# Token stage of an audio tower: loops unrolled, a sum moved into the products, square roots in two groups, 24 unread products ahead

## The edit

The loops are unrolled into orders written out by hand for ScalarE and VectorE. The polynomial is no longer squared by ScalarE: a row of ones in the signals and of 0.3 in the interpolation matrix shifts x, and VectorE makes 4 y + (y - 1)^2 from the interpolation and ScalarE's square. `kw` is not formed: the transform takes polynomial and Gaussian as two products accumulated in one bank, eight products a unit, over four banks. The magnitudes go in four chunks, roots of chunks 0 and 1 ahead of the seventh and eighth unit's end and of 2 and 3 behind; the set-up work of VectorE stands in one piece ahead of the maxima of chunks 2 and 3. The mirrored half of `hid` is copied by GpSimd. The four transfers of signals and the main pack are issued without waits between them, and TensorE makes 24 products of the constant matrix with itself, which nobody reads, before the first interpolation.

```diff
+TOK_ACT = ("K0 K1 K2 P0 K3 P1 K4 P2 K5 P3 K6 P4 S0 S1 K7 P5 T0 P6 T1 P7 A0 X0 S2 S3 A1 X1 T2 T3 A2 X2 A3 X3 "
+           "L0 L1 L2 L3").split()
+TOK_DVE = ("Q0 Q1 Q2 W0 Q3 W1 Q4 W2 Q5 W3 Q6 W4 M0 H0 M1 H1 Q7 W5 U0 G0 W6 U1 G1 W7 N0 N1 set-up M2 H2 M3 H3 "
+           "U2 G2 U3 G3 N2 N3 F0 F1 F2 F3").split()
...
-                    sp.dma_start(win[:, a:b], windows[:, a:b]).then_inc(win_loaded, 16)
-                    sp.wait_ge(win_loaded, 16 * (c + 1))
+                    sp.dma_start(win[:, a:b], windows[:, a:b]).then_inc(win_loaded[c], 16)
                 sp.dma_start(main[:, :], main_pack[:, :]).then_inc(main_loaded, 16)
...
+                def transform(u):
+                    pe.wait_ge(poly_ready, u + 1)
+                    pe.wait_ge(gauss_ready, u + 1)
+                    wait(pe, parts_ready, u - 3)
+                    for half in range(2):
+                        for pair in range(2):
+                            c = pair * LP + half * HP
+                            o = (half * 2 + pair) * 128
+                            for x in (poly, gauss):
+                                mm = nc.tensor.matmul(psD[u % 4][0:HP, o:o + 128], x[u % 2][:, c:c + HP], t("dft"),
+                                                      start=x is poly, stop=x is gauss)
+                    mm.then_inc(dft_ready, 1)
+
+                for n in range(24):
+                    nc.tensor.matmul(psD[n % 4][:, 0:128], t("dft"), t("dft"), start=True, stop=True)
                 interpolate(0)
-                bodies(pe, body)
+                interpolate(1)
+                for u in range(NQ):
+                    transform(u)
+                    if u + 2 < NQ:
+                        interpolate(u + 2)
                 setup_work["tensor"](pe)
...
+                def kernels(u):
+                    s = u % 2
+                    act.wait_ge(interp_ready, u + 1)
+                    wait(act, poly_ready, u - 1)
+                    f(sq[s][:, :], psI[s][:, 0:QF], ACT.Square, bias=t("b_gauss")).then_inc(square_ready, 1)
+                    act.wait_ge(square_ready, u + 1)
+                    wait(act, dft_ready, u - 1)
+                    f(gauss[s][:, :], sq[s][:, :], ACT.Exp, scale=-0.5).then_inc(gauss_ready, 1)
...
+                work = {"K": kernels, "P": squares, "S": magnitudes, "T": masks, "A": distances, "X": exponentials,
+                        "L": logarithms}
+                for name in TOK_ACT:
+                    work[name[0]](int(name[1]))
                 setup_work["scalar"](act)
...
+                def polynomials(u):
+                    s = u % 2
+                    dve.wait_ge(square_ready, u + 1)
+                    wait(dve, dft_ready, u - 1)
+                    stt(out=poly[s][:, :], in0=psI[s][:, 0:QF], scalar=4.0, in1=sq[s][:, :], op0=ALU.mult,
+                        op1=ALU.add).then_inc(poly_ready, 1)
...
+                work = {"Q": polynomials, "W": powers, "M": maxima, "H": thresholds, "U": kept, "G": gaps, "N": least,
+                        "F": finals}
+                for name in TOK_DVE:
+                    if name == "set-up":
+                        for piece in setup_work["vector"]:
+                            piece(dve)
+                    else:
+                        work[name[0]](int(name[1]))
+
+            @block.gpsimd
+            def _(pool):
+                for c in range(CHUNKS):
+                    pool.wait_ge(half_ready, c + 1)
+                    wait(pool, hid_ready, c)
+                    h = hidden(c)
+                    nc.gpsimd.tensor_copy(h[:, :, NBIN:D], h[:, :, NBIN - 2:0:-1]).then_inc(hid_ready, 1)
```

More of the change, by code:

```diff
@@ L55, in columns @@
     return out, at
-TOK_COLS, TOK_W = columns([("interp", 128), ("dft", 128), ("b_gauss", 1), ("b_poly", 1)])
+TOK_COLS, TOK_W = columns([("interp", 128), ("dft", 128), ("b_gauss", 1)])
 MAIN_COLS, MAIN_W = columns([
@@ L152, in tokens @@
         tok = sb("tok", [128, TOK_W], st)
-        win = sb("win", [2 * TAPS, NQ * QF], st)
+        win = sb("win", [2 * TAPS + 1, NQ * QF], st)
         power = sb("power", [HP, NT * NBIN], st)
[L155 to L158, removed]
+        sq, poly, gauss = ([sb(f"{n}{s}", [128, QF], st) for s in range(2)] for n in ("sq", "poly", "gauss"))
@@ L159, in tokens @@
         parts2 = [sb(f"parts2_{s}", [HP, 512], st) for s in range(2)]
[L160 to L164, removed]
+        CHUNKS = 4
+        CW, CT = NT * NBIN // CHUNKS, NT // CHUNKS
+        mag, d, e = (sb(n, [HP, NT * NBIN], st) for n in ("mag", "d", "e"))
         mx = sb("mx", [HP, NT], st)
         psI = [bank(f"psI{s}", st) for s in range(2)]
-        psD = [bank(f"psD{s}", st) for s in range(2)]
@@ L169, in tokens @@
[L169 to L176, removed]
@@ L177, in tokens @@
-        vec_step = sem("tok_vec_step")
+        psD = [bank(f"psD{s}", st) for s in range(4)]
+        tok_loaded = sem("tok_loaded")
+        win_loaded = [sem(f"win_loaded{c}") for c in range(4)]
+        interp_ready, square_ready, poly_ready, gauss_ready, dft_ready, parts_ready, power_ready = (
+            sem(n) for n in ("interp_ready", "square_ready", "poly_ready", "gauss_ready", "dft_ready", "parts_ready",
+                             "power_ready"))
+        mag_ready, top_ready, over_ready, mask_ready, kept_ready, gap_ready, gap_abs, exp_ready, least_ready, log_ready, \
+            half_ready, hid_ready = (sem("tok_" + n) for n in (
+                "mag_ready", "top_ready", "over_ready", "mask_ready", "kept_ready", "gap_ready", "gap_abs", "exp_ready",
+                "least_ready", "log_ready", "half_ready", "hid_ready"))
@@ L181, in t, with wait, span, view @@
             return tok[0:rows, at:at + width]
+        def wait(eng, signal, count):
+            if count > 0:
+                eng.wait_ge(signal, count)
+        def span(c):
+            return slice(c * CW, (c + 1) * CW)
+        def view(x, c):
+            return x[:, span(c)].rearrange("p (t f) -> p t f", f=NBIN)
+        def top(c):
+            return mx[:, c * CT:(c + 1) * CT].rearrange("p (t a) -> p t a", a=1).broadcast_to([HP, CT, NBIN])
+        def hidden(c):
+            return hid[:, c * CT * D:(c + 1) * CT * D].rearrange("p (t f) -> p t f", f=D)
         with nc.Block() as block:
@@ L194, in _ @@
             def _(pe):
-                pe.sem_inc(interp_ready, 2)
-                pe.sem_inc(dft_ready, 2)
                 pe.wait_ge(tok_loaded, 16)
[L199 to L219, removed]
@@ L221, in _, with interpolate @@
-                interpolate(0)
-                bodies(pe, body)
+                def interpolate(u):
+                    if u % 2 == 0:
+                        pe.wait_ge(win_loaded[u // 2], 16)
+                    wait(pe, square_ready, u - 1)
+                    wait(pe, poly_ready, u - 1)
+                    nc.tensor.matmul(psI[u % 2][:, 0:QF], t("interp", 2 * TAPS + 1), win[:, u * QF:(u + 1) * QF],
+                                     start=True, stop=True).then_inc(interp_ready, 1)
@@ L226, in _ @@
             def _(act):
-                for x in (poly_ready, square_ready, gauss_ready, parts_ready):
-                    act.sem_inc(x, 2)
+                f = nc.scalar.activation
                 act.wait_ge(tok_loaded, 16)
[L231 to L254, removed]
-                def magnitudes(c):
-                    a, b = c * CW, (c + 1) * CW
-                    act.wait_ge(power_ready, ready((c + 1) * NQ // 2 - 1))
-                    nc.scalar.activation(mag[:, a:b], power[:, a:b], ACT.Sqrt).then_inc(mag_ready, 1)
@@ L261, in _ @@
[L261 to L266, removed]
+                f(table[0:1, :], t("b_gauss", 1), ACT.Exp)
+                def kernels(u):
[6 more added lines that the diff above has]
+                    f(gauss[s][:, :], sq[s][:, :], ACT.Exp, scale=-0.5).then_inc(gauss_ready, 1)
@@ L267, in _, with squares, masks @@
+                def squares(u):
+                    act.wait_ge(dft_ready, u + 1)
+                    wait(act, power_ready, u - 1)
+                    f(parts2[u % 2][:, :], psD[u % 4][0:HP, :], ACT.Square).then_inc(parts_ready, 1)
+                def magnitudes(c):
+                    act.wait_ge(power_ready, 2 * c + 2)
+                    f(mag[:, span(c)], power[:, span(c)], ACT.Sqrt).then_inc(mag_ready, 1)
+                def masks(c):
                     act.wait_ge(over_ready, c + 1)
-                    nc.scalar.activation(e[:, a:b], d[:, a:b], ACT.Tanh, scale=0.5).then_inc(mask_ready, 1)
@@ L269, in _, with distances, exponentials @@
-                for c in range(2):
-                    a, b = c * CW, (c + 1) * CW
+                    f(e[:, span(c)], d[:, span(c)], ACT.Tanh, scale=0.5).then_inc(mask_ready, 1)
+                def distances(c):
                     act.wait_ge(gap_ready, c + 1)
-                    nc.scalar.activation(power[:, a:b], d[:, a:b], ACT.Abs).then_inc(gap_abs, 1)
```

(101 more changed lines are left out.)

## The program it belongs to

```python
interp = cubic_interpolate_1d(signal, 0.25)        # 4 points per sample
windows = interp[:, idx]                           # windows of 64 points, step 64
kw = 0.5 * (windows + 1.3) ** 2 + 0.5 * jnp.exp(-0.5 * (windows - 0.7) ** 2)
M = jnp.abs(jnp.fft.fft(kw, axis=-1))
Mmax = jnp.max(M, axis=-1, keepdims=True)
Mt = M * jax.nn.sigmoid(M - 0.12 * Mmax)
h = soft_minimum(Mt, 0.9 * Mmax, 1.0)              # -log(exp(-a) + exp(-b))
h = h + attention(layernorm(h))
h = h + experts(layernorm(h))
```

## Baseline

| what | us |
|---|---|
| device time, median of 3 (lowest, highest) | 439.13 (435.25, 440.02) |
| time of the profiled execution | 434.47 |
| its span | 432.7 |
| PE, DVE, ACT, POOL busy in the span | 351.0, 306.2, 272.4, 164.3 |
| PE busy from 16 to 26 us (granted clock 1.00) | 10.00 of 10 |
| token stage: first product, last transform, last write of `hid` | 6.08, 29.78, 53.73 |
| set-up work on DVE in the stage | 29.53 to 31.06 and 44.16 to 49.78 |
| one table load of ACT | 1.28 |
| granted clock from 34 to 62 us, by stretches | 0.67, then 0.50 |

### Its profile

How to read it: one execution, slowest core, us unless ns; L and a number is a source line. 1 busy time by engine, 2 the same in 40 slices (tenths; PEclk the granted TensorE clock), 3 DMA queues, 4 the chain that set the end, 5 groups by cost and what they waited for, 6 DMA issues and landing times. The chain is left out here.

```text
span 432.7 us, 6896 instructions
## 1 busy us (share of the span) xinstructions
PE 351.0 (81%) x2310; PEld 207.7 (48%) x2310; DVE 306.2 (71%) x614; ACT 272.4 (63%) x445; POOL 164.3 (38%) x163
## 2 busy tenths in 40 slices
PE   3970039999999243999999996599999999999992
PEld 1650024565665133777777775444445544434430
DVE  0269978999855985899999961447676576777631
ACT  3696735666566359688888831255666656676670
POOL 0000048999983542556666633312113031110100
PEclk9996559999889555599999997569999999999997
DMA  1150000000000000000000000000001010010011
GB/s 40 48 211 1 0 1 2 2 0 2 1 2 1 0 0 2 1 2 2 2 2 3 2 3 0 0 0 2 18 8 24 2 24 15 11 24 14 11 26 24
DMA packets 8521, 5.70 MB, mean 13 GB/s; under 512 B 8080, under 2 KB 8208, under 8 KB 8360
## 3 DMA queue, kind: packets, MB, share of 16 engines
q1 hardware_dynamic: 8488, 5.27, 4.2%
HBM read 3.23 MB, written 2.04 MB: 12 GB/s over the span
## 5 line engine op out<-in xcount | busy, mean ns | idle before, releaser
L1341 POOL TENSOR_TENSOR cen<-cen,main 125x8 f32<-125x8 f32 x16 | 26.9, 1682 | 57.6 <-DVE cen L1593 30.5
L950 POOL TENSOR_TENSOR turned<-ua,vb 128x250 f32<-128x250 f32 x32 | 26.1, 816 | 40.7 <-DVE vb L1088 37.2
L1621 DVE TENSOR_TENSOR zg<-sto,G 128x500 f32<-128x500 f32 x32 | 21.6, 674 | 22.5 <-PE G L1460 14.4
L1372 ACT ACTIVATE h<-A,main 128x500 f32<-128x500 f32 x56 | 35.2, 671 | 3.2 <-PE A L1412 3.2
L1420 PE MATMUL A<-h,main 128*64 128x500 f32 x128 | 30.4, 595 | 0.0
L951 POOL TENSOR_TENSOR turned<-ua,vb 128x250 f32<-128x250 f32 x32 | 29.9, 935 | 0.0
L1386 POOL TENSOR_TENSOR key<-gw,key 125x64 f32<-125x64 f32 x8 | 2.6, 321 | 70.1 <-DVE key L1588 70.1
L566 PE MATMUL in<-main,xn 125*128 125x125 f32 x32 | 5.3, 290 | 29.2 <-DVE xn L680 29.2
L1516 ACT ACTIVATE sto<-A,main 128x500 f32<-128x500 f32 x32 | 21.4, 673 | 8.3 <-PE A L1420 8.3
L729 POOL TENSOR_SCALAR rstd<-var 125x8 f32<-125x8 f32 x8 | 4.1, 513 | 58.6 <-DVE var L675 58.6
L1087 DVE TENSOR_TENSOR ua<-cs,at_ab 128x500 f32<-128x500 f32 x32 | 21.2, 662 | 3.9 <-ACT cs L972 3.9
(11 more groups left out here) (271 smaller groups left out, 1010.4 us busy)
## 6 DMA issues: line engine op xcount, KB each, us to landing
main<-main_pack SPq DMA_DIRECT2D x1, 2434.0 KB, 9.0
tower_out<-y SPq DMA_DIRECT2D x8, 125.0 KB
tower_out<-y SPq DMA_DIRECT2D x8, 124.0 KB
win<-windows SPq DMA_DIRECT2D x4, 148.4 KB
tok<-tok_pack SPq DMA_DIRECT2D x1, 129.0 KB, 2.2
```

Of the source, the lines that this page charges most:

```text
L950: g(x[:, 0, :], y[:, 0, :], z[:, 0, :], ALU.subtract)
L1341: nc.gpsimd.tensor_tensor(N.rstd[u % 2][:, :], N.var[u % 2][:, :], w("minus_half", HP), ALU.pow)\
L1372: x = nc.scalar.activation(dst[:, :], src, ACT.Relu, bias=bias)
L1621: v.tensor_tensor(zg[n][:, :], zr[n % 2][:, :], G[:, 0:QF], ALU.mult).then_inc(zg_done, 1)
```

## Forecast, written ahead of the run

TensorE was taken to bound the token stage until the last transform, at 35.5 us; some 23 us of tail end it at 58.5 instead of 53.7. 439.1 + 4.5, rounded to 443.5 us; 8 in 10 between 436.5 and 448.

## Timing with the edit

Change in run time: +1.8%.

| | us |
|---|---|
| kernel before, median of 10 (lowest, highest) | 435.50 (435.24, 440.02) |
| changed kernel, median of 10 (lowest, highest) | 444.38 (443.14, 447.42) |
| ratio, with its 95% interval | 1.0185 (1.0145 to 1.0224) |
| profiled execution of the changed kernel, and its span | 447.34, 445.5 |

The ratio is that of the means; the medians lie 8.9 us apart, 2.0%. The change made the kernel slower by 1.85%. Its first stage, from the first instruction to the next stage's first table load, ends at 64.7 us in the profile after and at 54.2 in the profile before. What comes behind took 380.8 and 378.5 us.

What follows compares the result with a forecast made beforehand.

Steps and rivals of the forecast that it cites:

- 8 us more of products: Transform on TensorE: doubled products make eight units take 2.0 instead of 1.0 us each, 8 us more.
- a first interpolation at 11.4 us: Start of TensorE's work: 24 unread products from 2.9 us, taken as 8.5 us, delay the first interpolation from 6.08 us.
- At full rate: TensorE behind the unread products: interpolations and transforms run at full rate from the first interpolation at about 11.4 us.
- two more table loads: Tail behind the last transform: two table loads of 1.28 us each come on top.
- Last transform: forecast 35.5 us: First unit ready at about 13.7 us; eight transforms and six interpolations (16 + 5.8 us) end at 35.5, against 29.78 before.
- forecast 23 us with ScalarE last: Tail behind the last transform: some 23 us, against 24.0 to the last write of hid before, ScalarE's sines last.
- half of the magnitudes ahead: Tail: half of the magnitudes is made earlier, but VectorE's set-up stands in one piece before the second half's maxima.
- Slower by over 1%: Whole kernel: outcome given chance 0.47, against 0.38 for within 1% and 0.15 for faster by over 1%.

## Afterwards

### Why the prediction was right in the time and wrong in a step

**The main cause.** TensorE sets the pace of the first stage, and it now needs longer: the last transform ends at 40.5 us instead of 29.8, 10.7 us later, while what follows it in the stage is as long as before (24.2 us and 24.4). The largest part of this is that the transform takes two accumulated products in place of a sum on VectorE and one product. At the full clock a unit holds TensorE for 2.97 us, where it took 1.98 before (two units in 1.94 + 2.01 us). Put alone into the kernel before, this part moves the end of the last transform from 29.8 to 38.5 us and makes the kernel 1.0% slower (442.73 us against 437.99; ratio 1.0101, interval 1.0023 to 1.0179). The prediction had this step right: 8 us more of products, not hidden, while ScalarE's and VectorE's savings were.

It is not shown that the loss would go with these products. The changed kernel with the sum on VectorE again took 449.29 us (1.0284 of the kernel before); with the sum on VectorE and no unread products either, it took 444.57 us (1.0148), no better than the whole change (1.0185). TensorE stayed at the lower rate from 14 us to the end of the stage in the one and through the whole stage in the other, and a unit took 3.96 us. So the rest of the change, with its new orders, costs about as much by itself, in a way that the forecast did not have.

**The second cause: the unread products.** Predicted was a first interpolation at 11.4 us, at full rate from there on. It started at 10.41 us; the 24 products took 7.49 us, where the forecast had taken 8.5 between bounds of 6.0 and 11.4. "At full rate" is the step that failed: the first two interpolations had it (1.94 us), but the granted clock was at 0.50 from 13.8 to 20.5 us while TensorE was busy throughout, which loses half of 6.7 us. Ahead of the fall TensorE had waited 0.67 us for the first unit's polynomial; whether this wait brought the fall about was not tried. The changed kernel without the unread products took 441.62 us (1.0112 of the kernel before, instead of 1.0185, with intervals that overlap), and in its trace the stage ends at 58.5 us instead of 64.7. Put alone into the kernel before, they made 439.54 us (1.0039, 0.9983 to 1.0096), which is not clear of no difference, and in the trace the last transform ended 6.0 us later. So their cost is seen in the traces, and in the times only in part: they delayed the start, and what they had warmed did not last, for the clock fell behind them in all four traces of kernels that have them.

**A term that was left out.** TensorE waits 2.37 us for the eighth unit. Its Gaussian stands on ScalarE behind two roots and a table load and is ready at 38.03 us; its polynomial stands on VectorE behind the maxima and thresholds of two chunks and is ready at 38.42, so VectorE's order ends the wait; with that table load alone gone it would have been as long. The forecast had no such wait; it had two more table loads, but put them in the tail.

**The sum.** Last transform: forecast 35.5 us. From the trace: 0.7 earlier by the start of the first transform (13.0 us instead of 13.7), 3.35 later by the clock, 2.37 by the wait: 40.5 us, which is what the trace shows. Tail, from there to the end of the stage: forecast 23 us with ScalarE last; ScalarE's last activation ended 24.0 us behind the last transform, as the last work of the stage. The forecast had half of the magnitudes ahead, but VectorE's work in the tail shrank by 3.1 us only: it was busy there for 19.86 us instead of 23.00, and idle for 4.4 instead of 1.4. With VectorE's set-up moved from the middle of the tail to behind the last minimum, the set-up held up the last sums instead of the maxima: the kernel then took 445.06 us, with a tail of 23.2 us. A slip besides: from 53.7 to 58.5 us the stage grows by 4.8 us, where the forecast added 4.5.

**Why the time came out near all the same.** Forecast 443.5 us, measured 444.38. But the forecast was 4.4 us above a median of 439.13 from three runs, 1.0%; the ten runs of the kernel before have a median of 435.50, and the change cost 8.9 us, twice the forecast. The cost was put 4.5 us too low, mostly by the clock and the wait that were missed, and the base 3.6 us too high. The two nearly cancelled, and that was luck. Slower by over 1% had the largest chance, 0.47.

**What stays open.** The profiled execution, 447.34 us, is one of the longer ones: its stage is 10.5 us longer than before and what follows 2.3, while the medians differ by 8.9. The 380.8 us behind the stage are 378.4 to 381.0 in the traces of all kernels here, without a pattern that goes with the change. How the unread products and the second products share the 8.9 us to the microsecond can't be said: the clock doesn't let them be added, as the last part shows.

### What to carry to other kernels

Moving a sum into the accumulation of a product is only free where TensorE isn't the engine that sets the pace; read that from the stretch, not from the whole. Products made to warm TensorE are paid at once in the start of real work, and their return must be looked up in the durations of the products behind them: here the clock fell behind them in all four traces. Before unrolling, look what stands ahead of each unit's work in every engine's order: here a table load stood ahead of the eighth unit's exponential and four operations on earlier chunks ahead of its polynomial, and TensorE, behind both, stood still for 2.37 us.

### What was not expected of the hardware

- A busy TensorE need not get its upper clock. With four products and one interpolation a unit in the unrolled order (the changed kernel with the sum on VectorE again) it was busy in 15.98 of 16.00 us at a granted clock of 0.51, and stayed at the 1.2 GHz level to the stage's end; the kernel took 449.29 us, 1.0284 of the kernel before, against 1.0185 with eight products a unit. Without unread products the same order was busy in 16.00 of 16.00 us, and each interpolation took 2.03 us instead of 1.10. With eight products a unit the clock rose after some units, at 20.5 us, or at about 12.7 us without the unread products; in the kernel before, with four products a unit in pairs of units, the durations fell to those of the full rate at 18.4 us. The Trainium skill says in "TensorE: Matmul & The Clock Gate", Part 1, that "the default state is throttled, and activity releases the throttle"; the traces agree that it starts slow (3.67 us for two interpolations, 1.94 later), but in these two runs it was not released, though the profile shows TensorE busy. Why is open.
- So taking work off TensorE can lengthen a stage: half of the transform's products went, and a unit took 3.96 us instead of 2.97.
- The granted clock in a profile's first rows can read 1.00 while the durations are those of half the rate (two interpolations in 3.67 us from 4.16 us on, in the changed kernel without the unread products); the durations decide.
- With 39 rows of signals instead of 38 and no waits between the transfers, the first of them had landed at 4.16 and 4.69 us in the two runs without unread products, instead of 6.08; which of the two did it wasn't tried.
